# A Mamba-2 block with adaptive norms on one core: scores and decay products of a block's second slot in another order

### What does this kernel compute?

```python
xz = xn @ in_proj_w.T                       # z, x, B, C, dt
xc = silu(causal_conv4(x_B_C) + conv_b)     # per channel
dt = softplus(dt_proj + dt_bias); A = -exp(A_log)
def step(h, inp):                           # 32 heads of 64, state of 64
    dA = exp(A * dt_t)
    h = dA * h + dt_t * x_t * B_t
    y = einsum('bhps,bs->bhp', h, C_t) + D_param * x_t
y = rmsnorm(y * silu(z)) @ out_proj_w.T
```

### What does the change do?

In a block's second slot (`at.st == 1`) TensorE does the scores behind the second channel tile, next to the transpose of B; VectorE copies g behind the second half of the tokens; GpSimd, working there on the first slot's heads (`m.st == 0`), takes the scaled C and the first gate ahead of the products with g, after a wait for the moved C. All else stays.

```diff
 # GpSimd
+                if mid and m.st == 0:
+                    pool.wait_ge(s["c_moved"], 16 * m.i + 16)
+                    scaled_c()
+                    if old:
+                        gate(0)
                 if mid:
                     pool.wait_ge(s["g_taken"], m.i + 1)
                     decay_matrix(0)
                     decay_matrix(1)
-                if old:
+                if old and not (mid and m.st == 0):
                     gate(0)
...
-                if mid:
+                if mid and m.st:
                     scaled_c()
 # VectorE
-                if new and at.st == 1:
-                    take_g()
                 if mid:
                     scans(1)
                     ends_of_products()
...
                 if mid:
                     take_tokens(1)
                 if new and at.st == 1:
+                    take_g()
                     take_b()
 # TensorE
-                if new and at.st == 1:
-                    scores()
                 if old:
                     outputs(1)
...
                 if new and at.st == 1:
+                    scores()
                     transpose_b()
```

### Where does the old version spend its time?

The page is one execution under the profiler, slowest core; times in us unless marked ns, Lnnn a source line. Parts: engine busy times, 40 slices in busy tenths (PEclk is TensorE's granted clock), DMA queues, the critical chain, the costliest instruction groups (busy, mean ns, idle before and its releaser), DMA issues. The chain is left out here.

```text
span 1535.4 us, 30806 instructions
## 1 busy us (share of the span) xinstructions
PE 1395.4 (91%) x10240; PEld 1124.9 (73%) x10240; DVE 1197.0 (78%) x2382; ACT 817.7 (53%) x2063; POOL 944.1 (61%) x699
## 2 busy tenths in 40 slices
PE   5689999999999999999999999999993899999994
PEld 3477777777777777777777777877772788888884
DVE  6888899889879989988998899898881655555552
ACT  5566656655655666566556556666653433333320
POOL 0278669758866876787688578768774033322222
PEclk7799999999999999999999999999997899999997
DMA  6533324323433342243334232433323211111110
GB/s 189 173 102 114 104 87 138 98 91 96 127 90 104 97 138 87 94 133 104 90 103 132 73 114 84 128 100 97 111 83 107 92 33 52 61 55 61 55 35 28
DMA packets 83068, 148.10 MB, mean 96 GB/s; under 512 B 9432, under 2 KB 47064, under 8 KB 82912
## 3 DMA queue, kind: packets, MB, share of 16 engines
q1 hardware_dynamic: 82912, 146.17, 30.6%
HBM read 131.44 MB, written 13.66 MB: 95 GB/s over the span
## 5 line engine op out<-in xcount | busy, mean ns | idle before, releaser
L380 POOL TENSOR_TENSOR dec<-dec,g_s 128x512 f32<-128x512 f32 x256 | 322.4, 1280 | 278.6 <-DVE w_end L784 184.3
L543 ACT ACTIVATE xw<-xdt,w_end 128x64 f32<-128x64 f32 x1024 | 257.7, 336 | 155.9 <-DVE w_end L784 151.3
L781 DVE TENSOR_TENSOR_SCAN dec<-a_bc,inj 128x512 f32<-128x512 f32 x256 | 297.3, 1202 | 19.0 <-issue 6.9
L689 DVE SCALAR_TENSOR_TENSOR xc<-pj,cw,xc 128x509 f32<-128x509 f32 (+2 forms) x384 | 261.9, 736 | 0.0
L917 PE MATMUL pj<-h_hi,w_hi 128*128 128x512 f32 x512 | 225.4, 440 | 17.6 <-DVE xc L689 17.6
L1061 PE MATMUL oa<-w_o,yb 128*128 128x256 f32 x1024 | 232.7, 380 | 0.0
L1061 PEld LDWEIGHTS oa<-w_o,yb 128*128 128x128 f32 x1024 | 192.6, 190 | 27.3 <-issue 0.2
L917 PE MATMUL pj<-h_hi,w_lo 128*128 128x512 f32 x512 | 206.5, 403 | 0.0
L917 PE MATMUL pj<-h_lo,w_hi 128*128 128x512 f32 x512 | 206.1, 403 | 0.0
L395 POOL TENSOR_TENSOR yb<-yb,xc 128x512 f32<-128x512 f32 x128 | 163.5, 1277 | 5.4 <-DVE xc L791 5.4
L405 POOL TENSOR_TENSOR acc<-acc,sq 128x512 f32<-128x512 f32 x120 | 155.0, 1291 | 11.4 <-POOL acc L405 8.0
(11 more groups left out here) (198 smaller groups left out, 2663.6 us busy)
## 6 DMA issues: line engine op xcount, KB each, us to landing
a_bc<-decay_scratch SPq DMA_DIRECT2D x128, 512.0 KB, 3.7
p_bc<-product_scratch SPq DMA_DIRECT2D x128, 256.0 KB, 4.0
dec<-w_in SPq DMA_DIRECT2D x17, 256.0 KB, 3.7
xt<-x SPq DMA_DIRECT2D x8, 512.0 KB, 4.8
h_scratch<-xt SPq DMA_DIRECT2D x8, 512.0 KB, 5.1
o_scratch<-o_acc SPq DMA_DIRECT2D x8, 512.0 KB, 5.4
x<-o_scratch SPq DMA_DIRECT2D x8, 512.0 KB, 3.8
hb<-h_scratch SPq DMA_DIRECT2D x8, 512.0 KB, 4.8
```

What stands on the lines that cost most here:

```text
L380: pool.tensor_tensor(d, d, g_s[:, m.q, :], ALU.mult).then_inc(s["m_done"], 1)
L543: last = act.activation(xw[:, c, h * HD:(h + 1) * HD], xdt[:, m.buf, c, h * HD:(h + 1) * HD], ACT.Copy, scale=w_end[:, m.buf, c, h:h + 1])
L689: dve.scalar_tensor_tensor(dst[:, off:T], bank[0:rows, 0:T - off], cw[0:rows, ch, k:k + 1], dst[:, off:T], ALU.mult, ALU.add).then_inc(ste ...
L781: dve.tensor_tensor_scan(dec[:, m.buf, h, :], a_bc[:, h, :], inj[:, :], 0.0, ALU.mult, ALU.add).then_inc(s["scan_done"], 1)
```

### What were the times without the change?

| what | value |
|---|---|
| time, median of 3 (range) | 1535.76 us (1534.26 to 1536.95) |
| profiled execution, its span | 1537.21 us, 1535.4 us |
| TensorE matmul busy | 1395.4 us, 91% |
| VectorE busy | 1197.0 us, 78% |
| ScalarE busy | 817.7 us, 53% |
| GpSimd busy | 944.1 us, 61% |
| scores (L1030) stalled for the DMA of C, 100 to 1150 us | 5.2 us, 6 times, longest 1.2 us |
| GpSimd's products (L380) idle for the copy of g, all blocks | 90.1 us, 8 times |

### What did the forecast say?

TensorE, busy 91% of the span, was taken to carry the time; a net 0.1 to 0.3 us later per block, partly absorbed, gave about 1 us over eight blocks: 1536.5 us, range 1532.5 to 1540.

### What happened to the run time?

The edit hardly moved the run time (+0.22%).

The changed kernel takes 1538.61 us (median of 20 runs) against 1535.49 us for the kernel before in the same comparison (20 runs): ratio 1.0022, 95% interval 1.0015 to 1.0029, or 3.1 us slower. The two profiled executions don't show that: their spans are 1535.4 and 1535.8 us. So the time has to be sought inside the traces.

A forecast was written before the change was run, and what follows sets the result against it.

The forecast's parts named there:

- The wait for C goes, a wait for the copy of g comes: Second slot: TensorE loses the scores' 0.57 us wait for C; transpose of B then waits for g's 0.69 us copy.
- Net 0.1 to 0.3 us later per block, part of it absorbed: Each block's second slot: TensorE 0.1 to 0.3 us later, partly absorbed by the next slot's wait for VectorE.
- GpSimd's gain lies off the path: GpSimd's 6.93 us idle gap takes scaled C and one gate; products end at 627.9 us, ahead of outputs at 630.75.
- The way to the other side: VectorE, free of its 1.14 us wait, paces the slots: 0.5 us per block back, 1532 us; faster had chance 0.2.
- Over eight blocks about 1 us: Whole run: the net delay per block, taken over all eight blocks, makes the kernel about 1 us slower.

### Why was the prediction right in the blocks and missed the first one?

The prediction was 1536.5 us with 1532.5 to 1540 as its range, no measurable change as the likeliest case; 1538.6 us is inside the range, but the loss of 3.1 us (0.22%, interval 0.15 to 0.29%) is three times the forecast 1 us.

- **"The wait for C goes, a wait for the copy of g comes": right, and about in size.** Between 100 and 1150 us TensorE stood 6.4 us ahead of the scores before (5.2 us for C, 1.2 us without a cause in the profile), and 6.4 us ahead of the transpose of B, for g, after. A single new wait was put at 0.78 us and was 0.88 us in a block in the middle of the run.
- **"Net 0.1 to 0.3 us later per block, part of it absorbed": about right in the middle of the run.** The transpose of B was put 0.33 us later, and the second slots became 0.43 to 0.47 us longer; the third slots gave back 0.24 to 0.69 us. Together they changed by -0.22 to +0.21 us in each of five blocks, +0.18 us in all. The new wait is not harmless: with the scores one step earlier, so that the copy of g hides under a tile, the ratio to the kernel before was 0.9992 (0.998 to 1.0005) instead of 1.0022, and those slots were about 0.6 us per block shorter than before. The new wait and the old one cancel.
- **"GpSimd's gain lies off the path": right.** Its idle time ahead of the products with g fell from 90.1 us to 18.1 us in eight blocks, but 74.7 us of idle time now stand ahead of the scaled C: it moved and did not shrink, and no time came back. (The end of the products, put at 627.9 us, adds up to 627.8; nothing hangs on it.)
- **The way to the other side, by which VectorE, free of its 1.14 us wait, brings back 0.5 us per block, did not come.** In that block VectorE waits 0.68 us for the scores and 0.61 us for the transpose of B instead.
- **"Over eight blocks about 1 us": the step that failed.** It took the first block for one of eight like the others. There the term was 1.74 us in the trace (the first accumulation, that is the first matmul of the output projection, at 97.44 us before, 99.18 after), not 0.1 to 0.3. With the first block alone in the old order the ratio was 0.9998 (0.9989 to 1.0007); with the first block alone in the new order, 1.0016 (1.0007 to 1.0025).

**The main cause** is thus the new order in the first block's second slot: alone there it made the kernel 2.6 us slower. The part of it that costs by itself is the scores' new place: with TensorE's and VectorE's part of the change alone, in that slot alone, the kernel was 2.1 us slower (ratio 1.0010, 1.0001 to 1.0019). There is no older work yet in that slot: TensorE had been idle for the first tokens, and did the scores in that gap (57.18 us). Moved behind the second tile they start at 63.38 us in the changed kernel, and all that follows, the copy of g, the transposes and copy of B, the convolution, is one chain: VectorE waits 2.41 us in it where it had waited 0.44, and starts its convolution 3.28 us later. Of these some 2.2 us were slack, since TensorE had stood waiting for ScalarE's weighted tokens; its third tile starts 1.11 us later (68.71 to 69.82). The rest up to 1.73 us at the next slot's start is the clock: the third and fourth tiles took 4.83 us instead of 4.21, at a granted clock of 0.50 and then 0.76 where it had been 0.58 and then 1.00. Why the clock rose later is not shown. All these figures are of the changed kernel, and so of both parts of the change together.

The second part, which the prediction left out, is GpSimd: its early scaled C held VectorE's small copy of end weights, ahead of the first tokens, for 1.59 us instead of 0.17. Moved alone, in the first block alone, it costs nothing measurable (ratio 1.0000, 0.9991 to 1.0009; first accumulation 0.70 us later), since VectorE would have waited 0.44 us there for the scores anyway. Beside the moved scores the trace shows more: with GpSimd kept off that copy in the changed kernel, the third tile starts at 68.08 us instead of 69.82 and the first accumulation at 97.26 instead of 99.18, no later than before the change, and the ratio is 1.0008 (0.9999 to 1.0017) instead of 1.0022 (1.0015 to 1.0029). How the loss divides between the two stays open. The intervals overlap, and two traces in which the scores stand in their new place and the copy is free have the first accumulation at 97.26 and at 99.34 us, with a granted clock of 0.81 and 0.50 from 60 to 64 us.

### What carries over to other kernels?

Price a reordering separately for the slots in which the pipeline fills: a wait that older work hides in steady state may there be the gap in which the moved work was free. When an operation that overwrites a bank is put right behind the one that fills it, count the copy between them as a wait; taking one wait off the path by making another of the same length is no gain. And compare marks in the stretch where the change acts, and repeated timings, not the spans of two profiled runs: here the spans differed by 0.4 us, the marks at the first accumulation by 1.74 and the medians by 3.1.

### What did the runs show of the hardware?

- A VectorE copy of 128x8 elements took 0.17 us with GpSimd idle, and 1.14 to 1.59 us in four kernels where GpSimd's 2.34 us multiply had started 0.8 to 1.2 us ahead of it; in all four it ended 0.03 us behind the multiply.
- After idle microseconds TensorE's clock differed between runs with the same list of its work. With the scores in the same new place in the first block, they took 2.07 us in one trace (granted clock 0.50 from 60 to 64 us, the 1.2 GHz level; TensorE had been idle for 4.00 us ahead of the transposes and the tile before them) and 1.16 us in another (0.81; 3.48 us). A tile near 48.8 us, ahead of all that the edits touch, began with none to five slow matmuls (0.63 us and more instead of 0.39) in the eight traces. The Trainium skill, page "TensorE: Matmul & The Clock Gate", section "What's actually happening", says that the number of slow matmuls at a kernel's start varies from run to run; these traces show the same behind waits inside a run. It is one reason why parts of the first block's loss can't be told apart to half a microsecond.
- Two slots at a block's border took together between 38.6 and 41.5 us in the trace of the kernel before, and 38.6 to 40.9 us after. That spread is nearly as large as the whole loss; its cause was not tried.
